# Quantised layer tile by tile with the weight products in its gaps, attention over 1601 keys with another front and other places for its side work, experts' layer with its weights held and 512 rows moving

## The edit

The quantised layer no longer works on pairs: each engine's list interleaves two tiles that are at different steps, the first rounding of the hidden values moves from VectorE to ScalarE (`round_hidden`), and the addition to `x` to GpSimd. Its weight preparation is split between VectorE and ScalarE, second matrix first. The 32 weight products become jobs between the steps of this layer, through one PSUM bank, with ScalarE keeping all results, and the stage `absorb_weights` is gone; the attention's tables are loaded in the same layer.

In the attention the work before the first batch stands in another order (rows first, then keys), one copy of the queries goes from ScalarE to VectorE, the queries are kept in four parts and not two, and the constants that name key tiles change; the 16 pieces of the maximum have a written count for each key tile.

The experts' layer takes four tiles (512 rows) at a time. 28 chunks of 128 hidden columns are the stationary operand and 512 rows move, so the hidden values come out already turned. The coefficients of the rows, split in three bfloat16 parts, are spread over a chunk's partitions by one bfloat16 product (`share_product`), and VectorE multiplies twice. The output is stored by groups of four tiles. The layout of the weights on the host follows. The diff is cut; of the functions that are replaced whole, the removed lines stand in the kernel above.

```diff
-def absorb_weights(nc, sem, raw, wbig, mw, wvo):
+def absorbing_jobs(raw, wbig, mw, wvo):
...
+    jobs = [(big, n, wbig[:, n % DC, n // DC, :], 2 * CQ, "big") for n in range(CP * DC)]
+    jobs += [(rotated, j, mw[:, j, :, :, :], 6 * DCX, "rotated") for j in range(CP)]
+    jobs += [(values, j, wvo[:, j, :], D, "values") for j in range(CP)]
+    return jobs
...
-    HEADS_AT = 2
+    HEADS_AT = 1
+    KEEP_AT = (0, 1, 2, 4)
+    ODD_AT = (0, 1)
+    KV_AT = 3
+    PIECES_AT = ((0, 0, 1, 3, 3, 5, 4), (0, 0, 0, 0, 0, 3, 3, 3, 3, 4))
     def pieces(e, kt, third):
-        start, end = (9, 3 * NEGATE_AT + 3) if e else (4, 3 * QUERIES_AT)
-        first = lambda k: min(max(0, -(-(k - start) * PIECES // (end - start))), PIECES)
-        return range(first(3 * kt + third), first(3 * kt + third + 1))
+        counts = PIECES_AT[e]
+        done = sum(counts[:kt])
+        here = counts[kt] if kt < len(counts) else 0
+        return range(done + (here * third + 2) // 3, done + (here * (third + 1) + 2) // 3)
...
             def before():
+                root(0)
+                rotate(0, 0)
+                rotate(0, 1)
+                sum_keys(0)
+                keep_kl(0)
+                rotate(1, 0)
+                rotate(1, 1)
+                sum_keys(1)
+                pool.wait_ge(s_kr, 2)
                 for i in range(2):
                     pool.memset(k2[i][DCX:P, :].bitcast(F32), 0.0).then_inc(s_set, 1)
                     pool.memset(q2[i][DCX:P, :, :, :].bitcast(F32), 0.0).then_inc(s_set, 1)
@@ -762,13 +752,8 @@
                 for i in range(2):
                     pool.memset(k2[i][DCX:DCX + 1, :].bitcast(F32), 1.0).then_inc(s_set, 1)
                 pool.wait_ge(s_set, 6)
-                root(0)
-                for n in range(2):
-                    rotate(n, 0)
-                    rotate(n, 1)
-                    sum_keys(n)
-                    keep_kl(n)
                 root(1)
+                keep_kl(1)
                 rotate(2, 0)
                 rotate(2, 1)
...
             def before():
-                pe.wait_ge(s_set, 6)
-                pe.wait_ge(s_one, 1)
-                for r in range(KROUNDS):
-                    turn_keys(0, r)
                 turn_x(0)
                 for j in range(0, CP + 2, 2):
                     if j < CP:
@@ -926,10 +907,15 @@
                         big(0, j + 1)
                     if j >= 2:
                         effective(0, j - 2)
+                    if j >= 4:
+                        turn_keys(0, j // 2 - 2)
+                turn_keys(0, KROUNDS - 1)
                 for i in range(PIECES):
                     max_scores(0, 0, 0, i)
-                for r in range(KROUNDS):
-                    turn_keys(1, r)
+                    if i % 4 == 3:
+                        turn_keys(1, i // 4)
+                pe.wait_ge(s_set, 6)
+                pe.wait_ge(s_one, 1)
                 max_rows(0, 0)
                 max_rows(0, 1)
...
-            def keep_queries(t, g):
+            def keep_queries(t, part):
+                g, e = divmod(part, 2)
                 act.wait_ge(s_eff, t * (CP // 2) + 2 * g + 2)
-                if g == 0 and not is_first(t):
+                if part == 0 and not is_first(t):
                     act.wait_ge(s_st, (2 * t - 1) * 2 * NKT)
-                    act.wait_ge(s_q2b, t)
-                for e in range(2):
-                    q = mx[g][DCX * e:DCX * e + DCX, 1, :].rearrange("p (j b s) -> p j b s", b=2, s=S)
-                    for up in range(2):
-                        act.copy(q1[0][DCX * up:DCX * up + DCX, e, 4 * g:4 * g + 4, :], q[:, :, 0, :])
-                    last = act.copy(qs[:, e, 4 * g:4 * g + 4, :], q[:, :, 1, :])
+                q = mx[g][DCX * e:DCX * e + DCX, 1, :].rearrange("p (j b s) -> p j b s", b=2, s=S)
+                for up in range(2):
+                    last = act.copy(q1[0][DCX * up:DCX * up + DCX, e, 4 * g:4 * g + 4, :], q[:, :, 0, :])
                 last.then_inc(s_q1a, 1)
...
             def before():
-                act.wait_ge(s_set, 6)
+                keep_x(0)
                 keep_kh(0)
                 keep_kv(0, 0)
-                for r in range(KROUNDS):
-                    keep_turned(0, 0, 0, r)
-                keep_x(0)
-                for g in range(2):
-                    keep_queries(0, g)
+                keep_queries(0, 0)
+                keep_queries(0, 1)
+                keep_turned(0, 0, 0, 0)
+                keep_turned(0, 0, 0, 1)
+                keep_queries(0, 2)
+                keep_queries(0, 3)
+                keep_turned(0, 0, 0, 2)
+                keep_turned(0, 0, 0, 3)
                 keep_kh(1)
                 for r in range(KROUNDS):
                     keep_turned(1, 0, 1, r)
+                act.wait_ge(s_set, 6)
                 keep_rows(0, 0, 0)
                 keep_rows(0, 0, 1)
...
                         keep_summed(n - 1)
-                    if kt == 0 and e == 0:
-                        odd_queries(t)
-                    if kt in (0, 1) and more and e == 1:
-                        keep_queries(t + 1, kt)
-                    if kt == 1 and next:
+                    if kt in ODD_AT and e == 0:
+                        odd_queries(t, ODD_AT.index(kt))
+                    if kt in KEEP_AT and more and e == 1:
+                        keep_queries(t + 1, KEEP_AT.index(kt))
+                    if kt == KV_AT and next:
                         keep_kv(n + 1, 1 - e)
...
+            def split(t, part):
+                g, e = divmod(part, 2)
+                dve.wait_ge(s_q1a, 4 * t + part + 1)
+                if part == 0 and not is_first(t):
+                    dve.wait_ge(s_q1b, 2 * t)
+                q = mx[g][DCX * e:DCX * e + DCX, 1, :].rearrange("p (j b s) -> p j b s", b=2, s=S)
+                dve.tensor_copy(qs[:, e, 4 * g:4 * g + 4, :], q[:, :, 1, :])
+                dve.tensor_tensor(q2[0][0:DCX, e, 4 * g:4 * g + 4, :], q[:, :, 0, :],
+                                  q1[0][0:DCX, e, 4 * g:4 * g + 4, :].bitcast(F32), ALU.subtract).then_inc(s_q2a, 1)
...
             def before():
+                gather(0, 0)
+                normalise(0)
                 dve.memset(ones[:, :], 1.0)
                 dve.tensor_copy(identb[:, :], ident[:, :]).then_inc(s_one, 1)
-                gather(0, 0)
-                normalise(0)
                 for j in range(CP):
                     rotate(0, j)
-                    if j == 5:
+                    if j == 7:
                         split(0, 0)
-                split(0, 1)
+                        split(0, 1)
                 gather(1, 2)
-                normalise(1)
+                split(0, 2)
+                split(0, 3)
                 for i in range(PIECES):
                     reduce_max(0, i)
+                    if i == 3:
+                        normalise(1)
                 negate_max(0, 4)
...
-                    step.done(dve.reciprocal(rc, sc))
-                    step.done(dve.tensor_tensor(w[:, :, :], w[:, :, :], rc.unsqueeze(2).broadcast_to([P, n, width]),
-                                                ALU.mult))
-                    step.done(dve.tensor_scalar(w[:, :, :], w[:, :, :], ROUND, ROUND, ALU.add, ALU.subtract))
-                    step.done(dve.tensor_scalar(q[:, :, :], w[:, :, :], 1.0, -1.0, ALU.min, ALU.max))
+                    dve.reciprocal(rc, sc).then_inc(s_scale, 1)
+                for m, (w, q, lo, n, width) in enumerate(order):
                     for i in range(n):
                         last = dve.tensor_scalar(diag[:, lo + i, :], ident[:, :], asum[:, lo + i:lo + i + 1], None,
                                                  ALU.mult)
-                last.then_inc(s_q1, 1)
+                    last.then_inc(s_diag, 1)
...
+            @block.scalar
+            def _(act):
+                for m, (w, q, lo, n, width) in enumerate(order):
+                    act.wait_ge(s_scale, m + 1)
+                    for i in range(n):
+                        last = act.activation(w[:, i, :], w[:, i, :], ACT.Identity, bias=bias[:, 0:1],
+                                              scale=rec[:, lo + i:lo + i + 1])
+                    last.then_inc(s_scaled, 1)
+                    act.wait_ge(s_clip, m + 1)
+                    act.activation(q[:, :, :], w[:, :, :], ACT.Identity, bias=bias[:, 1:2]).then_inc(s_q, 1)
+                act.wait_ge(s_rows, 2)
...
+    def job_range(t, half):
+        first = lambda k: max(0, k - JOBS_AT) * len(jobs) // (2 * NT - JOBS_AT)
+        return range(first(2 * t + half), first(2 * t + half + 1))
+    JOBS_AT = 3
...
+            def make(n):
+                product, j, _, _, kind = jobs[n]
+                pe.wait_ge(*arrived[kind])
+                if n > 0:
+                    pe.wait_ge(s_keep, n)
+                product(pe, made, j).then_inc(s_made, 1)
+            for t in range(2):
+                turn_y1(t)
+                up_product(t)
```

(217 more changed lines are left out.)

798 lines of the change are left out of this document (377 added, 421 removed).

## The program it belongs to

```python
def _layernorm(x, axis=-1, eps=1e-05):
    m = jnp.mean(x, axis=axis, keepdims=True)
    v = jnp.var(x, axis=axis, keepdims=True)
    return (x - m) / jnp.sqrt(v + eps)
...
    def _L0_ffn_ref(x, w1, w2):
        import jax, jax.numpy as jnp
...
        GELU_C = math.sqrt(2.0 / math.pi)

        def activation_quant(x):
            scale = 127.0 / jnp.clip(jnp.max(jnp.abs(x), axis=-1, keepdims=True), 1e-05, None)
            y = jnp.clip(jnp.round(x * scale), -128, 127) / scale
            return x + jax.lax.stop_gradient(y - x)

        def weight_quant(w):
            scale = jnp.clip(jnp.mean(jnp.abs(w), axis=-1, keepdims=True), 1e-05, None)
            quant = jnp.clip(jnp.round(w / scale), -1, 1) * scale
            w_q = w + jax.lax.stop_gradient(quant - w)
            return (w_q / scale, scale.T)
        def new_gelu(x):
            return 0.5 * x * (1.0 + jnp.tanh(GELU_C * (x + 0.044715 * x * x * x)))

        def bitlinear(x, w):
            x_q = activation_quant(x)
            w_q, scale = weight_quant(w)
            out = jnp.einsum('bsd,hd->bsh', x_q, w_q)
            return out * scale
        h = bitlinear(x, w1)
        h = new_gelu(h)
        return bitlinear(h, w2)

...
    def _L1_xattn_ref(hidden_q, kv_c, Wq, w_kc_q, w_kc_kv, W_qr, W_kr, Wo):
...
        def _apply_rope(x, sin, cos):
            return x * cos + _rotate_half(x) * sin
        Bv, Sv, _ = hidden_q.shape
        _, Lv, _ = kv_c.shape
        q_hk = (hidden_q @ Wq.T).reshape(Bv, Sv, H, K)
        q_big = jnp.einsum('bshk,hkq->bshq', q_hk, w_kc_q)
        sin_q, cos_q = _rope_tables(Sv, D_CQ)
        q_big = _apply_rope(q_big, sin_q[None, :, None, :], cos_q[None, :, None, :])
        sin_k, cos_k = _rope_tables(Lv, D_C)
        kv_r = _apply_rope(kv_c, sin_k[None], cos_k[None])
        q_r = jnp.einsum('bshq,hqr->bhsr', q_big, W_qr)
        k_r = jnp.einsum('bld,hdr->bhlr', kv_r, W_kr)
        scores = jnp.einsum('bhsr,bhlr->bhsl', q_r, k_r)
        attn = jax.nn.softmax(scores, axis=-1)
        ctx_c = jnp.einsum('bhsl,bld->bhsd', attn, kv_r)
        ctx_lat = jnp.einsum('bhsd,hkd->bhsk', ctx_c, w_kc_kv)
        ctx = ctx_lat.transpose(0, 2, 1, 3).reshape(Bv, Sv, H * K)
        return ctx @ Wo.T

...
    def _L1_ffn_ref(hidden_states, gate_w, sgate_w, w13, w2, shared_gate_up_w, shared_down_w):
        import jax, jax.numpy as jnp
...
        def _silu_and_mul(gu):
            g, u = jnp.split(gu, 2, axis=-1)
            return jax.nn.silu(g) * u
        B, S, H = hidden_states.shape
        x = hidden_states.reshape(-1, H)
        E = gate_w.shape[0]
        shared = _silu_and_mul(x @ shared_gate_up_w.T) @ shared_down_w.T
        shared = shared * jax.nn.sigmoid(x @ sgate_w.T)
        router_logits = x @ gate_w.T
        routing_weights = jax.nn.softmax(router_logits.astype(jnp.float32), axis=-1)
        topk_w, topk_ids = jax.lax.top_k(routing_weights, TOP_K)

        def body(acc, ew):
            w13_e, w2_e, e = ew
            coef = jnp.sum(jnp.where(topk_ids == e, topk_w, 0.0), axis=-1)
            h = _silu_and_mul(x @ w13_e.T)
            acc = acc + (h @ w2_e.T).astype(jnp.float32) * coef[:, None]
            return (acc, None)
        init = jnp.zeros((x.shape[0], H), dtype=jnp.float32)
        sparse_out, _ = jax.lax.scan(body, init, (w13, w2, jnp.arange(E)))
        out = shared + sparse_out.astype(x.dtype)
...
    x = x + _L0_xattn_ref(_layernorm(x, axis=-1), ctx_512, L0_xattn_Wq, L0_xattn_Wkv_expand, L0_xattn_Wout)
    x = x + _L0_attn_ref(_layernorm(x, axis=-1), L0_attn_Wq, L0_attn_bq, L0_attn_Wk, L0_attn_bk, L0_attn_Wv, L0_attn_bv, L0_attn_Wo, L0_attn_bo)
    x = x + _L0_ffn_ref(_layernorm(x, axis=-1), L0_ffn_w1, L0_ffn_w2)
    x = x + _L1_xattn_ref(_layernorm(x, axis=-1), ctx_512, L1_xattn_Wq, L1_xattn_w_kc_q, L1_xattn_w_kc_kv, L1_xattn_W_qr, L1_xattn_W_kr, L1_xattn_Wo)
    x = x + _L1_attn_ref(_layernorm(x, axis=-1), L1_attn_Wq, L1_attn_Wk, L1_attn_Wv, L1_attn_Wo)
    x = x + _L1_ffn_ref(_layernorm(x, axis=-1), L1_ffn_gate_w, L1_ffn_sgate_w, L1_ffn_w13, L1_ffn_w2, L1_ffn_shared_gate_up_w, L1_ffn_shared_down_w)
    return x
```

## Baseline

| | before |
|---|---|
| median of 3 runs | 3134.79 us |
| the profiled execution's own time | 3134.59 us |
| span of its profile | 3132.8 us |
| TensorE busy | 2743.6 us (88%) |
| VectorE busy | 1573.3 us (50%) |
| ScalarE busy | 1269.2 us (41%) |
| GpSimd busy | 1234.1 us (39%) |
| mean granted TensorE clock | 0.942 |

### One profiled run, no edit

The page is one execution under the profiler, slowest core; times in us unless marked ns, Lnnn a source line. Parts: engine busy times, 40 slices in busy tenths (PEclk is TensorE's granted clock), DMA queues, the critical chain, the costliest instruction groups (busy, mean ns, idle before and its releaser), DMA issues. The chain is left out here.

```text
span 3132.8 us, 50156 instructions
## 1 busy us (share of the span) xinstructions
PE 2743.6 (88%) x17688; PEld 1779.7 (57%) x17688; DVE 1573.3 (50%) x2714; ACT 1269.2 (41%) x2578; POOL 1234.1 (39%) x656
## 2 busy tenths in 40 slices
PE   6878345599999999999999999999969899999998
PEld 4656224464556455545554655465426577777776
DVE  4756676246445644654465446544529633333332
ACT  4557122134433544444445444544425433333332
POOL 1011000347667766776677657766740000000000
PEclk9989656689999999999999999999979999999999
DMA  1000300111110110111111011101030000000000
GB/s 44 1 16 0 131 0 0 62 42 40 43 38 27 53 42 27 38 53 38 31 38 53 30 39 38 53 27 43 16 161 0 1 1 0 0 0 0 0 0 27
DMA packets 26585, 98.12 MB, mean 31 GB/s; under 512 B 3808, under 2 KB 8544, under 8 KB 25120
## 3 DMA queue, kind: packets, MB, share of 16 engines
q1 hardware_dynamic: 24864, 94.15, 9.1%
q10 hardware_dynamic: 1664, 3.18, 0.3%
HBM read 55.71 MB, written 2.10 MB: 18 GB/s over the span
## 5 line engine op out<-in xcount | busy, mean ns | idle before, releaser
L755 POOL TENSOR_TENSOR cx_acc<-cx_acc,cx_prob 128x1024 f32<-128x1024 f32 (+1 forms) x352 | 835.1, 2373 | 396.6 <-ACT cx_prob L1043 389.2
L1043 ACT ACTIVATE cx_prob<-cx_st 128x512 f32<-128x512 f32 (+1 forms) x832 | 477.5, 596 | 539.4 <-PE cx_st L883 518.1
L1140 DVE TENSOR_REDUCE cx_mhalf<-cx_mx 128x1 f32<-128x804 f32 x512 | 485.7, 987 | 217.8 <-PE cx_mx L859 217.7
L894 PE MATMUL cx_av<-cx_prob,cx_kv 128*64 128x512 f32 (+1 forms) x1664 | 453.6, 624 | 0.0
L882 PE MATMUL cx_st<-cx_q,cx_k 128*128 128x512 f32 (+1 forms) x832 | 368.0, 442 | 42.6 <-ACT cx_prob L1043 42.0
L1606 PE MATMUL moe_gu<-moe_wgu,moe_xnT 128*128 128x352 f32 x1280 | 398.1, 462 | 0.0
L859 PE MATMUL cx_mx<-cx_kp,cx_q 128*128 128x402 f32 x1024 | 303.0, 379 | 62.5 <-DVE cx_mhalf L1140 59.2
L883 PE MATMUL cx_st<-cx_q,cx_k 128*128 128x512 f32 (+1 forms) x832 | 332.8, 400 | 0.0
L859 PEld LDWEIGHTS cx_mx<-cx_kp,cx_q 128*128 128x128 f32 x1024 | 174.1, 193 | 248.2 <-DVE cx_mhalf L1140 186.7
L1606 PEld LDWEIGHTS moe_gu<-moe_wgu,moe_xnT 128*128 128x128 f32 x1280 | 241.8, 191 | 124.4 <-issue 6.7
L1741 DVE SCALAR_TENSOR_TENSOR moe_hid<-moe_silu,moe_coef,moe_gu 128x176 f32<-128x176 f32 x320 | 126.9, 397 | 350.9 <-ACT moe_silu L1669 349.0
(11 more groups left out here) (210 smaller groups left out, 3667.9 us busy)
## 6 DMA issues: line engine op xcount, KB each, us to landing
cx_k<-cx_kp SPq DMA_DIRECT2D x32, 804.0 KB, 3.9
cx_ctx<-in_cx_ctxN SPq DMA_DIRECT2D x32, 416.0 KB, 3.2
cx_ctxr<-in_cx_ctxrN SPq DMA_DIRECT2D x32, 416.0 KB, 4.1
cx_k<-cx_kp SPq DMA_DIRECT2D x32, 402.0 KB, 5.2
moe_wgu<-in_moe_wgu SPq DMA_DIRECT2D x5, 1408.0 KB, 13.6
moe_wd<-in_moe_wd SPq DMA_DIRECT2D x4, 896.0 KB, 24.8
x_all<-in_x SPq DMA_DIRECT2D x1, 2048.0 KB, 4.0
cx_wq<-in_cx_wq SPq DMA_DIRECT2D x1, 2048.0 KB, 12.0
```

The costliest lines, as they stand in the source:

```text
L755: pool.tensor_tensor(acc[rows, :, :], sofar, prob[slot(kt)][rows, :, :], ALU.add).then_inc(s_acc, 1)
L894: last = pe.matmul(av[DCX * p:DCX * p + DCX, :], kv[e][0:nk(kt), kt, :], prob[slot(kt)][0:nk(kt), p, :], start=(kt == 0), stop=(kt == NKT ...
L1043: act.activation(prob[slot(kt)][rows, p, :], st[p][rows, :], ACT.Exp).then_inc(s_exp, 1)
L1140: dve.tensor_reduce(mhalf[:, i // 2, i % 2:i % 2 + 1], mx[i % 2][:, :, 0:KQ], AX.XY, ALU.max)\
```

## A guess before measuring

Each of four changed stages was bounded by something else, such as VectorE's chain in the quantised layer and TensorE in the experts' layer. Savings 50 + 13 + 9 + 10 + 40 + 18 = 140 us gave 2995 us, range 2945 to 3060.

## Timing with the edit

Faster: a run takes 5.1% less time than it did.

| | before | after |
|---|---|---|
| median | 3136.93 us (4 runs) | 2976.97 us (4 runs, 2975.01 to 2978.76) |
| ratio to before, with its 95% interval | | 0.949 (0.9473 to 0.9506) |
| the profiled execution's own time, and its span | 3134.59 and 3132.8 us | 2975.01 and 2973.2 us |
| mean granted TensorE clock | 0.942 | 0.966 |

By stage, read from the first and last instruction of each in the two traces. A stage ends where the next begins, so the rows add up to the difference of the spans, 159.6 us.

A forecast was written before the change was run, and what follows sets the result against it.

The forecast's parts named there:

- The weight products' stage: Between 520 and 570 us, where nothing else runs: the stage goes, its products enter the quantised layer, 50 us saved.
- the term that was mis-sized: Quantised layer: a tile falls from 10.3 to 9.5 us, 13 us saved; preparing weights and waiting for tables gives 9 more.
- the step that failed: Quantised layer: jobs share TensorE at granted clock 0.62 and a single bank, so the next tile's up product comes late.
- the sign of their effect: Quantised layer: inserted weight products delay the up product; in the slower case they lengthen each tile by 4 us, 64 us.
- The attention's front: Front of the large attention, TensorE busy 47 of 80 us: rows before keys, no wait for memsets, 10 us saved.
- The steady attention: Large attention's steady part: moving copies and reciprocals away from the maximum's pieces returns about 40 us.
- about 40 of 96 us of waits: Steady attention: TensorE's waits, 53.6 us for the maximum and 42.0 us for exponentials; five pieces in one key tile keep some.
- The experts' layer: Bound by TensorE, main products keep their columns; 18 us saved with the split store and the four-tile front counted.
- turning against spreading: Experts' layer: turning, 70 us by rows and some 50 in sequence, goes; 112 spreading products, 25 to 50 us, come; net 22.
- the split store: Experts' layer, output store: 5 us saved.
- the front of four tiles: Experts' layer: four tiles come before the first spreading product, costing 9 us.
- a term put at nothing: Last output and third small attention, behind the steady attention: the forecast for this stage was 0 us.

## Review

### Why the forecast of 2995 us was near the measured 2977 us, and where its terms were not

The kernel took 2976.97 us against 3136.93 us before, 160 us less; 140 us had been forecast. The main causes of the outcome are four: the weight products no longer have a stage (43 us), a quantised layer that works tile by tile with less on VectorE (27 us, and 9 us more by TensorE's clock), a front of the attention in which TensorE doesn't wait for GpSimd (30 us), and shorter stops of the steady attention and of the experts' layer (26 and 20 us). That the total came within 20 us is in part luck: the quantised layer and the front gave 23 and 20 us more than forecast, the weight products' stage, the steady attention and the stage behind it 7, 14 and 4.5 us less.

**The weight products' stage.** 50 us were forecast and 43.3 us left. The forecast counted the stage from 520 us, but the quantised layer ends at 528.3 us. With the products put back behind the layer the stage took 34 us and the kernel 46.7 us more (3023.63 us). The step holds, 7 us smaller.

**The quantised layer: the term that was mis-sized.** The forecast took 9.5 us for a tile, with TensorE at the granted clock of 0.62 that the trace before had, and counted the products of the weights only as a burden on TensorE that makes the next tile's up product late. That is the step that failed. The layer saved 36.1 us, where 13 were forecast. With work in its gaps TensorE was busy for 65% of the time in the layer's middle, and not 43%, and its granted clock there was 0.92 (0.82 over the whole layer). The four up products of a tile came to 1.04 us in place of 1.78 us, VectorE waited 0.58 us for them and not 2.25 us, and a tile took 7.0 us. With the weight products moved out of the gaps to behind the layer, the clock was 0.57 in the same stretch and the tile 8.7 us. So the forecast had the sign of their effect wrong, which is 9 us. It also gave too little to the rest, which is the larger part: without the products in the gaps the layer took 143.0 us, 26.8 us less than in pairs. How these divide between the work tile by tile and the 30.8 us of work that left VectorE in this layer stays open. The size of the clock's part is not sharp. In the seven profiles of this study with a tile by tile layer, the six with products in the gaps have 133.5 to 133.7 us four times, and 138.6 and 141.5 us where the clock was lower (0.80 and 0.71 over the layer); the one without has 143.0 us.

The Trainium skill, TensorE: Matmul & The Clock Gate, section Loop structure matters more than you think, says that the loop nest decides whether matmuls run at the full clock. This trace agrees: 0.92 against 0.57 for the same layer with and without the inserted products.

**The attention's front: mis-sized.** 10 us were forecast for the new order and 30 us came. The forecast took TensorE's busy share of the stage and not the place of its idle time. In the trace before, TensorE's first instruction there had an idle time of 22.93 us ahead of it, released by GpSimd, 17 us of it inside the stage:

```profile
588.73 1.09 PE L798 MATMUL cx_misc<-ident,cx_khl 128*128 128x128 f32 x4 [22.93 <-POOL cx_khl L738]
```

With the old order alone put back, the front took 80.2 us again, TensorE stood still for 17 us, and the kernel took 3002.73 us, 26 us more. That the clock then has to rise anew (0.50 in the first 17 us, 0.81 with the new order) is a consequence of the order.

**The steady attention: 14 us too high, and without the two waits that grew.** The forecast was that moving copies and reciprocals to other key tiles would return about 40 of 96 us of waits. The waits it named did fall by 74 us (95.6 to 21.6 us), but the stage gained only 26 us: the wait for the keys' low part grew by 32 us and that ahead of turning the rows by 13 us. That the sum came within 14 us is in part luck. Nor were the new key tiles needed for it: with the old ones put back alone, and the moved copy kept, the kernel was not slower but took 2966.77 us. Two things happened that the forecast didn't have.

First, the change makes the wait for exponentials shorter in two ways. Before, six copies of queries and one of values stood between two pairs of exponentials in ScalarE's queue (1026.99 to 1030.05 us of the trace before). Spreading them over key tiles takes the wait from 42.0 to 7.2 us, taking one in three of them to VectorE to 22.7 us. With the copy back on ScalarE and the new key tiles the kernel took 2983.57 us, with both put back 3004.96 us. So the pair is worth 28 us, and one of the two would have done. With the moved copy alone half of the gain is another thing: of 37.8 us in this stretch, 18.0 us are shorter products, at a clock without dips (see the last section). Why the dips went with it no run shows.

Second, the gain was given back by an engine off the critical path. GpSimd adds 2.37 us of exponentials for each key tile. Where the pieces of the maximum left the first key tiles, TensorE went through these faster than GpSimd could add, GpSimd ran back to back, and the keys' low part, which follows in its list, came late: 37.6 us of waits in 15 places. The trace of the kernel after shows the crowded stretch (GpSimd, no idle time in brackets) and the stop:

```profile
1011.29 7.31 POOL L736 TENSOR_TENSOR cx_acc<-cx_acc,cx_prob 128x1024 f32<-128x1024 f32 x3
1018.57 1.96 POOL L715 TENSOR_TENSOR cx_kr<-cx_ctx,cx_ctxr 128x832 f32<-128x832 f32 x1
1020.48 7.29 POOL L736 TENSOR_TENSOR cx_acc<-cx_acc,cx_prob 128x1024 f32<-128x1024 f32 x3
1027.73 1.93 POOL L719 TENSOR_TENSOR cx_khl<-cx_kr,cx_khl 128x832 f32<-128x832 f32 x1
```

```profile
1029.72 1.11 PE L783 MATMUL cx_misc<-ident,cx_khl 128*128 128x128 f32 x4 [2.48 <-POOL cx_khl L719]
1030.48 0.78 PE L867 MATMUL cx_st<-cx_q,cx_k 128*128 128x512 f32 x1
```

With the keys turned one key tile later, and nothing else changed, the kernel took 2944.64 us, 32 us less. In the stretch between the first and the last denominators 24 us of that are idle time of TensorE and 8 us shorter products. That shows the stop to be a price of the new key tiles; it is not all of what they cost, since 17 us of it came back as a longer wait of the denominators for GpSimd's sum.

**The experts' layer.** 18 us were forecast (22 for turning against spreading, 5 for the split store, 9 back for the front of four tiles) and 19.7 us came. The end after the last update of `x` fell from about 8 to about 3 us, as forecast. The spreading product was bounded between 25 and 50 us for 112 of them; each takes 0.22 us of TensorE's sequence, 24.6 us in all, just under the low end. The Trainium skill, TensorE: Matmul & The Clock Gate, section Back-to-back issue gap, gives N / 2.4 + 2.5 ns for a single product at the full clock, which makes an estimate of 0.216 us for 512 columns; the trace agrees with 0.22 us. For a long stream of weight loads and products the same section has 131 ns, which this trace doesn't show.

**The last output and the third small attention: a term put at nothing.** They took 4.5 us more. The traces show where. Between them stands a block in which SyncE issues the loads of the attention's and the experts' weights, and in both traces the other engines go on 0.5 us after its last issue. The issues for the experts' weights now take longer, and `moe_owner` is a new one. These are the last issues and VectorE's first instruction behind them, before and then after the change:

```profile
2318.86 2.48 SPq L1794 DMA_DIRECT2D moe_wgu<-in_moe_wgu  x5
2321.38 1.98 SPq L1794 DMA_DIRECT2D moe_wd<-in_moe_wd  x4
2323.86 0.43 DVE L404 BATCH_NORM_STATS2 a_stats<-x_all 128x6 f32<-128x256 f32 x1 [8.00 <-PEq L1787]
...
2173.48 3.49 SPq L2018 DMA_DIRECT2D moe_wgu<-in_moe_wgu  x7
2177.01 4.00 SPq L2018 DMA_DIRECT2D moe_wd<-in_moe_wd  x4
2181.05 2.11 SPq L2018 DMA_DIRECT2D moe_owner<-in_moe_owner  x1
2183.66 0.43 DVE L404 BATCH_NORM_STATS2 a_stats<-x_all 128x6 f32<-128x256 f32 x1 [12.87 <-PEq L2011]
```

The idle time of VectorE there grew from 8.00 to 12.87 us, which is the 4.5 us and a little more. It was read from the traces, and no run was made for it.

**What stays open.** How the experts' gain divides between its own parts was read from the traces and not isolated by a run.

### What to carry to other kernels

Price a product that moves into an engine's gaps at both levels of TensorE's clock, and ask which level the stage will have with the gaps filled: here filling them made the layer's other products shorter. Where a stage begins, look for the first instruction's idle time and its releaser before taking a busy share. When side work is moved away from the first stop of a pipeline, check each slower engine that runs along (here 2.37 us of GpSimd for each key tile) in the stretch that becomes shorter, and test two changes made for the same wait one at a time, since either may be enough. When two orders are compared, compare TensorE's idle time and its busy time apart: here the faster of two kernels waited longer.

### What the runs showed of the hardware that had not been expected

The granted clock fell within a stage in which TensorE is busy for 95% of the time. Of the stretches of 10 us of the steady attention after the change, seven have a clock of 0.83 or less, and each of the seven lies at one of the 15 stops of TensorE for the keys' low part; this is the pair around the stop at 1027 us above:

```profile
1020.00:1030.00 10.00, 7.52 (x34) 4.39 (x33) 6.78 (x8) 3.14 (x5) 9.84 (x6) 0.95 0.25 85
1030.00:1040.00 10.00, 9.83 (x36) 5.85 (x35) 5.33 (x6) 3.56 (x6) 6.93 (x4) 0.71 0.00 0
```

Right behind the wait of 2.48 us the first scores take 0.78 and 0.63 us in place of 0.39 us, so that this stop costs more than its length. Eight of the 15 stops have no such dip, though they are as long. Nor is a stop of this length needed: before the change, where the longest wait of this kind was 0.4 us and the longest for exponentials 1.8 us, ten stretches of 10 us between 700 and 2300 us had a clock of 0.83 to 0.86. With the old key tiles and the copy on VectorE, and with the keys turned later, none had a dip. For the keys turned later that goes with 8.3 us less of TensorE's busy time than in the kernel after, and for the moved copy, with the old key tiles, with 18.0 us less than where the copy was on ScalarE. What makes a dip come or stay away is not shown.
